# Expert blocks of nine and of six slots, and a second Gelu on ScalarE in the first block

### What is the reference?

```python
scores = softmax(mean(x, axis=1) @ Wg.T)              # x: 64 images x 37 tokens x 192
sel = top_k(scores, 1)                                # one of 3 experts for an image
h = gelu(einsum('bth,ehf->betf', x, W1) + b1, approximate=False)   # f: 768
y = einsum('betf,efh->beth', h, W2) + b2
out = einsum('beth,be->bth', y, scores * one_hot(sel, 3))
```

### What does the change do?

Five blocks hold nine slots and are always full; five more hold six, 75 slots in all (64 = 5 x 9 + 19, and 19 images with three experts need at most five blocks of six). Routing gives an expert's images first to the blocks of nine, then to those of six, with a longer chain of small VectorE instructions, and 15 filler matmuls stand where 8 stood. In the first block ScalarE applies the Gelu twice to three of the six hidden groups: once into the float16 high half, once into float32, so that VectorE's cast falls away there. ScalarE's copies into slot order go one block ahead, from block 1 on, instead of two. The three stores of one late tile that ScalarE issued are issued by the sync engine.

The diff, without the allocation of the new small tiles:

```diff
 
 BI = 9
+SI = 6
+LARGE = -(-(IMAGES - EXPERTS * (BI - 1)) // BI)
+REST_IMAGES = IMAGES - LARGE * BI
+SMALL = (REST_IMAGES + EXPERTS * (SI - 1)) // SI
+SIZES = (BI,) * LARGE + (SI,) * SMALL
+BLOCKS = LARGE + SMALL
+OFFS = tuple(sum(SIZES[:j]) for j in range(BLOCKS + 1))
 BW = BI * TOK
 HW = BW - TT + 128
-BLOCKS = (IMAGES + EXPERTS * (BI - 1)) // BI
-ROUND = -(-IMAGES // BI)
-SLOTS = BLOCKS * BI
+NINES = IMAGES // BI
+SIXES = -(-REST_IMAGES // SI)
+SLOTS = OFFS[-1]
 STILES = SLOTS // TI
 BT = BI // TI
+NINES_AT, SIXES_AT = 0, NINES
+BLOCK_AT = SIXES_AT + SIXES
+SLOT_AT = BLOCK_AT + max(LARGE, SMALL)
+EMPTY_AT = SLOT_AT + SLOTS
+STEPS = EMPTY_AT + SLOTS
 IR = 40
 SR = (TI - 1) * TOK + IR
 ROWS = IMAGES * TOK
...
-        ACT_STORES = tuple((STILES - 4, a) for a in range(TI)) + ((STILES - 2, 1), (STILES - 2, 2), (STILES - 1, 2))
+        DIRECT = ((0, 1), (0, 3), (0, 5))
+        ACT_STORES = ((STILES - 2, 1), (STILES - 2, 2), (STILES - 1, 2))
+        BLOCK_OF = [j for j in range(BLOCKS) for _ in range(SIZES[j] // TI)]
+        STEP_AT = {BT: range(FM), SI // TI: (0, 1, 3, 4)}
...
-                pool.tensor_tensor(gated_b2[t % 2][:], b2_sb[:, at(e[t // BT] * DIM, DIM)],
+                pool.tensor_tensor(gated_b2[t % 2][:], b2_sb[:, at(e[BLOCK_OF[t]] * DIM, DIM)],
...
+                if (j, m) == DIRECT[0]:
+                    act.wait_ge(hid_padded, 1)
                 act.wait_ge(hid_done, j * FM + m + 1)
                 if j > 0 or m >= 2:
                     act.wait_ge(hid_low, j * FM + (m - 1))
-                act.activation(hid[m % 2][:], gelu_ps[m][:, 0:BW], ACT.Gelu, bias=b1_sb[:, at(e * FM + m, 1)],
+                if (j, m) in DIRECT:
+                    act.activation(hid_hl[:, j % 2, 0, m, 0:SIZES[j] * TOK], gelu_ps[m][:, 0:SIZES[j] * TOK], ACT.Gelu,
+                                   bias=b1_sb[:, at(e * FM + m, 1)], scale=1.0 / SPLIT).then_inc(hid_direct, 1)
+                act.activation(hid[m % 2][:, 0:SIZES[j] * TOK], gelu_ps[m][:, 0:SIZES[j] * TOK], ACT.Gelu, bias=b1_sb[:, at(e * FM + m, 1)],
                                scale=1.0 / SPLIT).then_inc(gelu_done, 1)
 
             expert_regs = [act.alloc_register(f"act_expert{i}") for i in range(BLOCKS)]
...
                     gelu(j, m, e[j])
-                    if m % 2 == 0 and j + 2 < BLOCKS:
-                        to = (j + 2) * BI + m // 2 * TI
+                    if 1 <= j < BLOCKS - 1 and m < SIZES[j + 1] // TI:
+                        to = OFFS[j + 1] + m * TI
                         sort(range(to, to + TI))
             act.wait_ge(targets_ready, 1)
             target_regs = [act.alloc_register(f"act_target{i}") for i in range(len(ACT_STORES))]
...
                       start=True, stop=True).then_inc(ranked, 1)
-            keep_busy(8)
+            keep_busy(15)
...
-                    mm = pe.matmul(gelu_ps[m][:, 0:BW],
+                    mm = pe.matmul(gelu_ps[m][:, 0:SIZES[j] * TOK],
                                    w1_hl[:, wh, at(e * (2 * FFN) + (kc * FFN + m * 128), 128)],
-                                   x_sorted[:, slot, j * BW:(j + 1) * BW], start=(i == 0), stop=(i == len(PARTS) - 1))
+                                   x_sorted[:, slot, OFFS[j] * TOK:OFFS[j + 1] * TOK], start=(i == 0), stop=(i == len(PARTS) - 1))
                 mm.then_inc(hid_done, 1)
 
             def outputs(j, e, step):
 
-                t, half = j * BT + step // 2, step % 2
+                t, half = OFFS[j] // TI + step // 2, step % 2
                 if half == 0 and t >= 2:
                     pe.wait_ge(y_taken, t - 1)
                 for m in range(half * FM // 2, (half + 1) * FM // 2):
...
                     pe.wait_ge(sorted_pool, OWN * (j + 1))
                 elif j < BLOCKS:
-                    pe.wait_ge(sorted_act, 2 * OWN + BI * (j - 1))
+                    pe.wait_ge(sorted_act, 2 * OWN + OFFS[j + 1] - 2 * BI)
                 for m in range(FM):
                     if j < BLOCKS:
                         hidden(j, e[j], m)
-                    if j > 0:
-                        outputs(j - 1, e[j - 1], m)
+                    if j > 0 and m in STEP_AT[SIZES[j - 1] // TI]:
+                        outputs(j - 1, e[j - 1], STEP_AT[SIZES[j - 1] // TI].index(m))
 
         @block.vector
         def _(dve):
...
             dve.wait_ge(ranked, 1)
-            then(dve.tensor_tensor(over[:],
-                                   att_ps[0:IMAGES, EXPERTS:2 * EXPERTS].unsqueeze(2)
-                                   .broadcast_to([IMAGES, EXPERTS, ROUND]),
-                                   steps_sb[:, 0:ROUND].unsqueeze(1).broadcast_to([IMAGES, EXPERTS, ROUND]),
-                                   ALU.is_gt))
-            then(dve.tensor_reduce(start[:, 1:EXPERTS + 1], over[:], AX, ALU.add))
-            then(dve.tensor_tensor(start[:, 2:3], start[:, 1:2], start[:, 2:3], ALU.add))
-
-            then(dve.scalar_tensor_tensor(out=place_e[:], in0=start[:, 0:EXPERTS], scalar=float(BI),
-                                          in1=att_ps[0:IMAGES, 0:EXPERTS], op0=ALU.mult, op1=ALU.add))
-            then(dve.tensor_tensor(place_c[:], place_e[:], chosen[:], ALU.mult))
-            then(dve.tensor_reduce(place[:], place_c[:], AX, ALU.add))
-            dve.tensor_scalar(taken[:, 0, :], steps_sb[:, ROUND + BLOCKS:ROUND + BLOCKS + SLOTS], place[:], None, ALU.is_equal)\
+            counts, ranks = att_ps[0:IMAGES, EXPERTS:2 * EXPERTS], att_ps[0:IMAGES, 0:EXPERTS]
+
+            def also(ins):
+
+                nonlocal step
+                step += 1
+                ins.then_inc(routing, 1)
+
+            dve.wait_ge(start_zeroed, 2)
+            then(dve.tensor_tensor(over[:], counts.unsqueeze(2).broadcast_to([IMAGES, EXPERTS, NINES]),
+                                   steps_sb[:, NINES_AT:NINES_AT + NINES].unsqueeze(1)
+                                   .broadcast_to([IMAGES, EXPERTS, NINES]), ALU.is_ge))
+            for k in range(1, EXPERTS + 1):
+                also(dve.tensor_reduce(start[:, k:k + 1], over[:, 0:k, :].rearrange("p e n -> p (e n)"), AX, ALU.add))
+            dve.wait_ge(routing, step)
+            then(dve.tensor_scalar(start[:], start[:], float(LARGE), None, ALU.min))
+            then(dve.tensor_tensor(larges[:], start[:, 1:EXPERTS + 1], start[:, 0:EXPERTS], ALU.subtract))
+            also(dve.scalar_tensor_tensor(out=rest[:], in0=larges[:], scalar=-float(BI), in1=counts,
+                                          op0=ALU.mult, op1=ALU.add))
+            then(dve.scalar_tensor_tensor(out=behind[:], in0=larges[:], scalar=-float(BI), in1=ranks,
+                                          op0=ALU.mult, op1=ALU.add))
+            also(dve.tensor_tensor(over_six[:], rest[:].unsqueeze(2).broadcast_to([IMAGES, EXPERTS, SIXES]),
+                                   steps_sb[:, SIXES_AT:SIXES_AT + SIXES].unsqueeze(1)
+                                   .broadcast_to([IMAGES, EXPERTS, SIXES]), ALU.is_gt))
+            also(dve.scalar_tensor_tensor(out=in_small[:], in0=behind[:], scalar=0.0, in1=chosen[:],
+                                          op0=ALU.is_ge, op1=ALU.mult))
+            also(dve.scalar_tensor_tensor(out=in_large[:], in0=behind[:], scalar=0.0, in1=chosen[:],
+                                          op0=ALU.is_lt, op1=ALU.mult))
+            then(dve.scalar_tensor_tensor(out=large_end[:], in0=start[:, 1:EXPERTS + 1], scalar=float(BI), in1=behind[:],
+                                          op0=ALU.mult, op1=ALU.add))
+            for k in range(1, EXPERTS):
+                also(dve.tensor_reduce(small_at[:, k:k + 1], over_six[:, 0:k, :].rearrange("p e n -> p (e n)"), AX,
+                                       ALU.add))
+            also(dve.scalar_tensor_tensor(out=place_e[:, 0, :], in0=behind[:], scalar=float(LARGE * BI), in1=in_small[:],
+                                          op0=ALU.add, op1=ALU.mult))
+            then(dve.tensor_tensor(place_e[:, 1, :], large_end[:], in_large[:], ALU.mult))
+            then(dve.scalar_tensor_tensor(out=place_e[:, 2, :], in0=small_at[:, 0:EXPERTS], scalar=float(SI),
+                                          in1=in_small[:], op0=ALU.mult, op1=ALU.mult))
+            then(dve.tensor_reduce(place[:], place_e[:].rearrange("p q e -> p (q e)"), AX, ALU.add))
+            dve.tensor_scalar(taken[:, 0, :], steps_sb[:, SLOT_AT:SLOT_AT + SLOTS], place[:], None, ALU.is_equal)\
                 .then_inc(taken_ready, 1)
 
             for k in range(2):
-                then(dve.tensor_scalar(begun[:, k, :], steps_sb[0:1, ROUND:ROUND + BLOCKS], start[0:1, k + 1:k + 2],
-                                       None, ALU.is_ge))
+                also(dve.tensor_scalar(begun[:, k, 0:LARGE], steps_sb[0:1, BLOCK_AT:BLOCK_AT + LARGE],
+                                       start[0:1, k + 1:k + 2], None, ALU.is_ge))
+                then(dve.tensor_scalar(begun[:, k, LARGE:], steps_sb[0:1, BLOCK_AT:BLOCK_AT + SMALL],
```

(50 more changed lines are left out.)

### Where does the old version spend its time?

One profiled execution on the slowest core, in us unless ns is written; L12 is line 12 of the kernel. 1 busy time (PEld: TensorE's weight loads), 2 busy tenths in 40 slices (PEclk: granted clock), 3 DMA queues, 4 the chain that ended last, 5 costly groups with the idle time before them and its releaser, 6 DMA issues.

```text
span 287.5 us, 9274 instructions
## 1 busy us (share of the span) xinstructions
PE 275.7 (96%) x3414; PEld 225.8 (79%) x3414; DVE 231.0 (80%) x548; ACT 146.6 (51%) x334; POOL 177.8 (62%) x216
## 2 busy tenths in 40 slices
PE   8999899999999999999999999999979999999995
PEld 3778779897989888897989777854658888788785
DVE  0196849898989989797989897856888979989982
ACT  0155273848476565657484625314665556554330
POOL 0234454757677675957575725321588898988991
PEclk9999999999999999999999999999999999999999
DMA  5799403030301113030000010000012222222222
GB/s 190 237 408 371 138 3 121 3 120 1 115 10 53 70 16 108 2 121 5 24 2 26 2 25 2 23 21 0 12 49 72 62 62 62 64 72 68 58 57 64
DMA packets 13148, 21.00 MB, mean 73 GB/s; under 512 B 4106, under 2 KB 10582, under 8 KB 12850
## 3 DMA queue, kind: packets, MB, share of 16 engines
q1 hardware_dynamic: 9672, 17.56, 18.3%
q0 software_dynamic: 2160, 2.39, 3.6%
q10 hardware_dynamic: 1274, 0.48, 0.7%
HBM read 16.09 MB, written 4.31 MB: 71 GB/s over the span
## 4 chain that ended last, share of the span: by engine, by line
PE 51%; DVE 27%; ACT 10%; issue 9%; DVEq 1%; ACTq 0%; POOL 0%; POOLq 0%
PE turn_ps L962 6%; PE att_ps L962 5%; PE score_ps L682 5%; PE work_ps L948 4%; PE score_ps L948 4%; PE att_ps L792 4%; DVE row_max L1059 4%; ACT k_x L544 4%; PE work_ps L741 4%; PE score_ps L762 3%; DVE v_bd L1049 3%; DVE row_sum L1071 3%; PE work_ps L691 3%; DVE early L1270 2%; DVE prob L1064 2%
## 5 line engine op out<-in xcount | busy, mean ns | idle before, releaser
L414 POOL TENSOR_TENSOR prob<-prob,inv_sum 128x444 f32<-128x444 f32 x32 | 29.8, 932 | 43.8 <-DVE inv_sum L1076 43.8
L489 POOL DMA_INDIRECT staged<-h_rows,row_i x27 | 34.1, 1264 | 8.3 <-issue 6.9
L549 ACT ACTIVATE prob<-prob 128x444 f32<-128x444 f32 x32 | 18.4, 573 | 40.5 <-DVE prob L1064 40.5
L1272 DVE TENSOR_TENSOR early<-hid,early 128x333 f16<-128x333 f32 x54 | 34.4, 637 | 1.9
L1270 DVE CAST early<-hid 128x333 f16<-128x333 f32 x54 | 29.1, 538 | 5.7 <-ACT hid L658 5.1
L741 PE MATMUL work_ps<-qkv_hl,xn_room 128*128 128x192 f16 x320 | 30.1, 246 | 0.0
L704 PE MATMUL work_ps<-tok_hl,x_room 128*128 128x192 f16 x324 | 29.7, 246 | 0.0
L962 PE MATMUL turn_ps<-w_hl,early 128*128 x252 | 26.0, 247 | 2.2 <-DVE early L1272 1.4
L704 PEld LDWEIGHTS work_ps<-tok_hl,x_room 128*128 128x128 f16 x324 | 27.3, 98 | 0.1
L741 PEld LDWEIGHTS work_ps<-qkv_hl,xn_room 128*128 128x128 f16 x320 | 26.1, 98 | 1.4 <-issue 0.2
L962 PEld LDWEIGHTS turn_ps<-w_hl,early 128*128 128x128 f16 x252 | 20.7, 98 | 6.8 <-issue 2.8
(11 more groups left out here) (136 smaller groups left out, 593.4 us busy)
## 6 DMA issues: line engine op xcount, KB each, us to landing
early<-in_x SPq DMA_DIRECT2D x11, 666.0 KB, 4.2
staged<-in_w SPq DMA_DIRECT2D x1, 2304.0 KB
out<-staged SPq DMA_DIRECT2D x75, 30.0 KB
staged<-in_w SPq DMA_DIRECT2D x1, 1728.0 KB
h_rows<-h SPq DMA_DIRECT2D x10, 144.0 KB
early<-in_tok_w SPq DMA_DIRECT2D x1, 576.0 KB, 4.4
early<-in_w_in SPq DMA_DIRECT2D x1, 576.0 KB, 4.1
staged<-h_rows,row_i POOLq DMA_INDIRECT x27, 3.6
```

The costliest lines, as they stand in the source:

```text
L414: pool.tensor_tensor(pr, pr, inv_sum[i % 2][:].unsqueeze(2).broadcast_to([128, HEADS, TOK]), ALU.mult).then_inc(prob_ready, 1)
L489: pool.indirect_dma_start(h_slot[:, t, :], None, h_rows[:], bass.IndirectOffsetOnAxis(ap=row_i[:, t:t + 1], axis=0), bounds_check=ROWS - 1 ...
L1272: dve.tensor_tensor(hl, hid[m % 2][:], hh, ALU.subtract).then_inc(hid_low, 1)
```

### How long did it take before?

| | |
|---|---|
| time, median of 3 (us) | 288.95 (288.87 to 288.98) |
| profiled execution, its own time (us) | 289.48 |
| its span (us) | 287.5 |
| instructions | 9274 |
| PE busy | 275.7 us, 96% |
| PE weight load busy | 225.8 us, 79% |
| VectorE (DVE) busy | 231.0 us, 80% |
| ScalarE (ACT) busy | 146.6 us, 51% |
| GpSimd (POOL) busy | 177.8 us, 62% |
| granted TensorE clock | 0.999 |

### What happened to the run time?

Change in run time: +0.47%.

| | before | changed |
|---|---|---|
| median (us) | 289.51 (8 runs, 288.87 to 290.21) | 290.72 (8 runs, 290.28 to 291.41) |
| ratio to before | 1 | 1.0047 (1.0032 to 1.0062) |
| profiled execution, its own time (us) | 289.48 | 290.28 |
| its span (us) | 287.5 | 288.4 |
| first tile taken by VectorE (`take`), start (us) | 215.04 | 215.44 |

The kernel became slower by half a per cent, where 284.3 us was forecast. The granted TensorE clock of the changed profile is 0.993 against 0.999; the difference lies in the first 40 us (0.96 against 1.00), the stretch from 195 to 275 us ran at 1.00 in both, and the fillers start at 196.35 us against 196.31, so the clock does not explain the result. First the page of the changed kernel, the line of busy times: share of the span and number of instructions.

The account below looks back on a forecast made before the run. TensorE was taken to set the pace in the expert stage. From 288.95 us: - 5.8 (TensorE work) + 1.6 (fillers) - 1.4 (start) + 1.0 (small blocks and end) = 284.3 us, range 282.6 to 286.4 us.

Parts of the forecast that it names:

- the price of the small blocks: Blocks of six: six splits and two tile results cost VectorE 5.9 us against TensorE's 5.8; 1.0 us charged together with the end.
- the uncovered end: Kernel end: no output group covers the last hidden group's Gelu and split; 1.0 us charged together with the small blocks.
- VectorE's split: Cast and subtraction per hidden group: 0.54 + 0.65 = 1.19 us at 333 columns, estimated about 0.84 us at 222.
- The rival: Small blocks: split shrinks only to 1.02 us, five blocks take 6.9 us each, start saves nothing; 290.2 us; slower overall 0.04.
- TensorE's saved work: Expert stage: output work falls 3.0 us, hidden work from 38.3 to 35.4 us; about 5.8 us leave the path.
- The fillers: Routing: filler matmuls go from 8 to 15, adding 1.6 us; VectorE's longer chain expected to fit under them.
- The start: First two blocks: ScalarE's second Gelu takes three casts off VectorE and ScalarE has no copying in block 0; 1.4 us saved.
- The tail: Kernel end: the last hidden group's Gelu and split lie uncovered; 1.0 us charged for this and the small blocks together.

### Why was the prediction wrong?

**The main cause.** The change took 5.8 us of work off TensorE, but in the blocks of six slots TensorE no longer sets the pace. There VectorE does. It splits each hidden group into two float16 halves with a cast and a subtraction, and both are held up by GpSimd's instructions (the product and the addition of the second bias, and the gathers), so that they hardly shrink with the columns. With GpSimd's product and addition left out for the tiles of these blocks the changed kernel took 285.19 instead of 290.72 us, and the split of a hidden group fell from 1.16 to 0.77 us. The same removal in the kernel before, with blocks of nine throughout, changed nothing (ratio 0.9990, 0.9974 to 1.0006). VectorE did not wait for GpSimd's results in the tiles of these blocks: its last wait for an addition, 0.55 us, was for the last tile of the blocks of nine. With three of six casts of each small block moved to ScalarE and all GpSimd work left in place it took 286.63 us.

**The step that failed** was the price of the small blocks: VectorE was to be as fast there as TensorE within 0.1 us (5.9 against 5.8 us for a block of six), and this and the uncovered end together were put at 1.0 us. The small blocks alone measured 5.4 us: the profiled span from the first to the last tile result would have fallen from 70.09 by 5.8 us to 64.3 us, and it was 69.73 us. The mis-sized term is VectorE's split, 1.19 us at 333 columns and estimated at 0.84 us at 222. It was 1.16 us while GpSimd worked and 0.66 us alone. A mean of a busy group contains the instructions' own work and their hold-ups. The own work shrank, from 0.84 us (0.33 + 0.51, read ahead of GpSimd's first product in the kernel before) to 0.66 us. The rest, the hold-up, grew from 0.35 to 0.50 us for a split. The kernel before showed the difference already: its casts took 0.33 us there and 0.54 us on average later. Besides, a block of six has as many casts and subtractions as one of nine, 12, so each tile of three images now needs six of them instead of four.

Two tiles, one block of six, were taken every 7.6 us, where TensorE has 5.8 us of work: 1.8 us lost in each of the three blocks whose results were taken from 254 to 277 us. Up to there the changed kernel went as fast as the run without the products (38.92 and 38.95 us from the first take on), over the three blocks it took 22.88 us against 17.31, and in the rest 7.93 us against 8.34. That makes 5.1 us more than in that run.

The hold-up fits the Trainium skill, page "SBUF — State Buffer", section "Who interferes with whom": VectorE and GpSimd share a pair of SBUF ports. A cast in a two-port mode contends with GpSimd for it, and an instruction with two SBUF inputs with a GpSimd instruction that reads SBUF; whoever issues first gets the pair for the whole instruction. The trace agrees: subtraction (two SBUF inputs) and cast ended 0.1 to 0.3 us behind the GpSimd instruction beside them, 0.57 to 0.69 us long instead of 0.39 and 0.27, while the take of a result, with one input in PSUM, stayed at 0.40 to 0.42 us.

**The rival** that the prediction named as the strongest way to end slower had the outline of the mechanism and nearly the time: a split of 1.02 us, all five small blocks at 6.9 us, nothing saved at the start, 290.2 us. The nearness is in part luck: the split was 1.16 us, three blocks and not five lost time, the start did give 1.2 us back, and 0.85 us were lost at the end. Slower had been given a chance of 4 in 100, though the 0.84 us behind it was an estimate for which no instruction of 222 columns had been read.

**TensorE's saved work**, 5.8 us for two tiles fewer and 30 hidden groups of 222 columns, was right: without GpSimd's products the first to last tile took 64.59 us, against the 64.3 us that 70.09 - 5.8 gives. The hidden group of 222 columns took 0.48 us against the 0.47 us forecast.

**The fillers** were priced at 1.6 us for seven more, with VectorE's longer chain fitting under them, and that was right: 15 took 3.34 us, 1.5 us more than 8. VectorE's last instruction of the chain ended at 199.23 us and the fillers at 199.69, 0.46 us later; before, this slack was 0.16 us. So some 0.3 us of the 1.5 were not needed by the chain, an estimate from these rows; fewer fillers were not tried.

**The start**, where the second Gelu was to shorten TensorE's waits in the first two blocks by 1.4 us, was about right: routing ended 1.56 us later and the first tile was taken 0.40 us later, so 1.2 us came back. No run parts the second Gelu from the later copies of ScalarE, so which of them gave it is not shown.

**The tail** was lengthened, but not as foreseen. The prediction expected the last hidden group's Gelu and split to lie uncovered; TensorE waited 0.23 us there. The span ends 3.2 us behind the last tile's result instead of 2.4. Before, the last three tiles were taken 1.48 and 1.49 us apart; in the changed kernel 0.74 and 1.48. The sync engine still had other stores to issue and issued its last at about 286.6 us instead of 285.8. Three stores of the tile ahead of these, moved back to ScalarE, changed nothing (ratio 1.0044). With the second size set to nine the last results came 1.13 to 1.40 us apart, and the end was 3.3 us behind the last. All runs with the changed spacing of 0.74 and 1.48 us ended 3.1 to 3.5 us behind the last result. Tightly spaced results are common to all of these, but that a pile of the last two tiles' stores sets the end is argued, not shown; moving those stores was not tried.

**The account** in the profiled spans: - 5.8 (TensorE) + 1.56 (routing) - 1.16 (start) + 5.4 (small blocks) + 0.85 (tail) = + 0.85 us, against 288.4 - 287.5 = 0.9 us. The 5.4 us is what is left over between the first and the last tile, so this sum must come out; what supports it is the run without the products, by which it is 5.1 us. The parts outside the blocks of six, measured by themselves with the second size set to nine, cost 1.1 us (ratio 1.0039, 1.0023 to 1.0054).

**What stays open.** With GpSimd's sum computed into an unused tile and not awaited, the kernel took 288.72 us, 2.0 us less, though no visible wait of VectorE for GpSimd went away. The casts became shorter in that run (0.48 against 0.585 us), and GpSimd's addition took 0.54 instead of 0.635 us. Which of the changes to GpSimd's work shortened the casts is not shown. Nor is the share of the gathers: with the products left out the gathers stayed, and only half as many casts ended behind one.

### What carries over to other kernels?

Before a shrunk tile is priced by the ratio of its columns, look for the shortest duration of the same instruction in the trace: the difference to the mean is waiting, and here it did not shrink with the columns (0.35 us for a split at 333 columns, 0.50 us at 222). Smaller blocks save work on the engine that streams columns and leave the number of instructions per block on every other engine; compare each one's time per block at the new size, with its hold-ups left in, with the pacing engine's. To find out whether one engine holds another up, take its work away in the version with the slack and in the one without: here the same removal was worth nothing in one and 5.5 us in the other.

### What did the runs show that was not expected?

- A 222-column cast and subtraction took 0.27 to 0.28 and 0.39 us alone, against 0.32 to 0.34 and 0.51 us at 333 columns, and 0.585 and 0.579 us on average beside a working GpSimd.
- How much a hold-up costs depends on how the two engines' instructions fall. With the second size set to nine the 333-column casts took 0.343 us on average, and 0.556 us in the kernel before, with the same work on GpSimd.
- In the changed kernel casts that began 0.24 to 0.26 us behind the start of a gather (1.24 us long) took 0.27 us; those that began 0.34 us or more behind it took 0.64 to 0.97 us and ended just behind it, unless its end was near. With GpSimd's products gone some began 0.41 to 0.49 us behind a gather's start and took 0.27 or 0.28 us all the same. What decides between the two is open.
- Leaving out instructions on GpSimd made VectorE's instructions shorter by a fifth (1.21 to 0.94 us for a split) in the kernel before, with no effect on its time.
